# Four input buffers, loads split from the layernorm, and the normalizing step on VectorE, in a transformer block

## The diff under test

The input buffer `xa` grows from two tiles to four, with a semaphore for each. The chain of a tile, until now one function that emits load, statistics and normalizing step, is split in a load part and a layernorm part. In the projections the loads of the next group are emitted after step 3 and its layernorms after step 9 (before: both after step 11). In the MLP the loads of the next group's first four tiles are emitted after step 16; at the start of a group the last four tiles' loads and layernorms come as two runs of four, with the transposes behind each run (before: chain and transposes tile by tile). The normalizing step becomes one VectorE instruction, `(x - mean) * rstd`, in place of a small VectorE instruction for `-mean * rstd` and a ScalarE activation. The bias row `bq` loses its own buffer and lives in `kbufs`; it is loaded and cast again before the second sequence, through `xa`, and the first load of keys waits for the last value projection. `chain_p3` is split like `chain_p1`, and the transposes with their copies become `p3_transp`. The semaphore `misc` leaves the fences.

```diff
-    xa = sb("xa", [128, 2 * 1024], F32)
+    xa = sb("xa", [128, 4 * 1024], F32)
-    bq = sb("bq", [1, E3], BF16)
+    bq = kbufs[0:1, 0:E3]
...
     for s in range(NSEQ):
+        if s > 0:
+            bqf2 = xa.bitcast(F32)[0:1, 0:E3]
+            bl2 = ("misc", P.em(syn, lambda e, o=bqf2,
+                                in2=bqkv.rearrange("(a e) -> a e", a=1):
+                                e.dma_start(out=o, in_=in2),
+                                inc="misc", amt=16))
+            bq_tok = P.em(act, lambda e, o=bq, i=bqf2:
+                          e.activation(out=o, in_=i, func=AF.Copy),
+                          waits=[bl2], inc="act")
+            bq_gate = ("act", bq_tok)
...
-        def chain_p1(tile):
+        def chain_p1_load(tile):
+            sl4 = tile % 4
+            xsrc = xa[:, sl4 * 1024:(sl4 + 1) * 1024]
+            lsem = ("lda", "ldb", "ldc", "ldd")[sl4]
+            load_tok[tile] = (lsem, P.em(
+                syn, lambda e, o=xsrc, i=t_in[s, tile * 128:(tile + 1) * 128, :]:
+                e.dma_start(out=o, in_=i),
+                waits=[apply_tok.get(tile - 4), dbg_gate.get(tile - 2),
+                       bq_gate if tile < 4 else None],
+                inc=lsem, amt=16))
+
+        def chain_p1_ln(tile):
+            sl4 = tile % 4
+            r = tile % 2
...
             ag, rs = ln_stats(r, xsrc, extra)
-            nm = P.em(dve, lambda e, o=st_negmr(r), i=st_mean(r), r2=st_rstd(r):
-                      e.scalar_tensor_tensor(out=o, in0=i, scalar=-1.0, in1=r2,
-                                             op0=ALU.mult, op1=ALU.mult),
-                      waits=[("act", rs), ("dve", ag)], inc="dve")
-            ap_ = P.em(act, lambda e, o=lo, i=xsrc, sc=st_rstd(r), b=st_negmr(r):
-                       e.activation(out=o, in_=i, func=AF.Identity,
-                                    scale=sc, bias=b),
-                       waits=[("dve", nm), ("act", rs),
+            ap_ = P.em(dve, lambda e, o=lo, i=xsrc, m=st_mean(r), rr=st_rstd(r):
+                       e.tensor_scalar(out=o, in0=i, scalar1=m, scalar2=rr,
+                                       op0=ALU.subtract, op1=ALU.mult),
+                       waits=[("act", rs), ("dve", ag),
                               ("pe", transp_tok.get(tile - 4))],
-                       inc="act")
+                       inc="dve")
...
-                if e_ == 11 and g + 1 < NG1:
+                if e_ == 3 and g + 1 < NG1:
                     for tl in range(4 * (g + 1), 4 * (g + 1) + 4):
-                        chain_p1(tl)
+                        chain_p1_load(tl)
+                if e_ == 9 and g + 1 < NG1:
+                    for tl in range(4 * (g + 1), 4 * (g + 1) + 4):
+                        chain_p1_ln(tl)
...
-                               ("ksr", ks_relay[si])],
+                               ("ksr", ks_relay[si]),
+                               ("pe", vlast_tok[NG1 - 1]
+                                if (b == 0 and si == 0) else None)],
...
         for g in range(NG3):
-            for j in range(8):
-                if (g, j) not in apply3_tok:
-                    chain_p3(g, j)
...
+            for j in range(4):
+                if (g, j) not in load3_tok:
+                    chain_p3_load(g, j)
+            for j in range(4):
+                if (g, j) not in apply3_tok:
+                    chain_p3_ln(g, j)
+            for j in range(4, 8):
+                chain_p3_load(g, j)
+            for j in range(4):
+                p3_transp(g, j)
+            for j in range(4, 8):
+                chain_p3_ln(g, j)
+            for j in range(4, 8):
+                p3_transp(g, j)
...
+                if h == 16 and g + 1 < NG3:
+                    for jn in range(4):
+                        chain_p3_load(g + 1, jn)
                 if h == 23:
                     gu_last[g] = mm
                     if g + 1 < NG3:
                         for jn in range(4):
-                            chain_p3(g + 1, jn)
+                            chain_p3_ln(g + 1, jn)
```

More of the change, by code:

```diff
@@ L20 @@
 SEMS = ("pe", "act", "dve", "pool",
-        "lda", "ldb", "wla", "wlb", "qa", "qb", "ka", "kb", "xba", "xbb",
+        "lda", "ldb", "ldc", "ldd",
+        "wla", "wlb", "qa", "qb", "ka", "kb", "xba", "xbb",
         "sxa", "sxb", "qt", "ks", "misc", "psa", "psb", "qtr", "ksr")
@@ L50 @@
     FENCE_SEMS = ("pe", "act", "dve", "pool", "sxa", "sxb", "qt", "ks",
-                  "psa", "psb", "misc")
+                  "psa", "psb")
     def fence(self):
@@ L229, in build_nc @@
     for s in range(NSEQ):
+        if s > 0:
[8 more added lines that the diff above has]
+            bq_gate = ("act", bq_tok)
+        else:
+            bq_gate = ("act", bq_tok)
         p1s = contextlib.ExitStack()
@@ L267, in wload @@
                                 waits=[free], inc=wsem, amt=16))
-        def chain_p1(tile):
-            sl = tile % 2
+        def chain_p1_load(tile):
             sl4 = tile % 4
-            r = sl
-            xsrc = xa[:, sl * 1024:(sl + 1) * 1024]
-            lo = lnout[:, sl4 * 1024:(sl4 + 1) * 1024]
[L275 to L281, removed]
+            xsrc = xa[:, sl4 * 1024:(sl4 + 1) * 1024]
[6 more added lines that the diff above has]
+                inc=lsem, amt=16))
@@ L282, in chain_p1 @@
+        def chain_p1_ln(tile):
+            sl4 = tile % 4
+            r = tile % 2
+            xsrc = xa[:, sl4 * 1024:(sl4 + 1) * 1024]
+            lo = lnout[:, sl4 * 1024:(sl4 + 1) * 1024]
             rl = ring_last.get(r)
-            extra = [lt] + ([("act", rl[0]), ("dve", rl[1])] if rl else [])
+            extra = [load_tok[tile]] + ([("act", rl[0]), ("dve", rl[1])]
+                                        if rl else [])
             ag, rs = ln_stats(r, xsrc, extra)
-            nm = P.em(dve, lambda e, o=st_negmr(r), i=st_mean(r), r2=st_rstd(r):
-                      e.scalar_tensor_tensor(out=o, in0=i, scalar=-1.0, in1=r2,
-                                             op0=ALU.mult, op1=ALU.mult),
-                      waits=[("act", rs), ("dve", ag)], inc="dve")
@@ L293, in chain_p1 @@
                               ("pe", transp_tok.get(tile - 4))],
-                       inc="act")
-            apply_tok[tile] = ap_
-            ring_last[r] = (ap_, nm)
+                       inc="dve")
+            apply_tok[tile] = ("dve", ap_)
+            ring_last[r] = (rs, ap_)
+        load_tok = {}
         for tile in range(4):
-            chain_p1(tile)
+            chain_p1_load(tile)
+        for tile in range(4):
+            chain_p1_ln(tile)
         for g in range(NG1):
@@ L315, in build_nc @@
                               e.transpose(out=o, in_=i, identity=ident[:]),
-                              waits=[("act", ap_), ("dve", copy_tok.get(tile - 2))],
+                              waits=[ap_, ("dve", copy_tok.get(tile - 2))],
                               inc="pe" if c == 7 else None)
@@ L686, in build_nc, with chain_p3_load, chain_p3_ln @@
         gu_last, dn_last = {}, {}
-        def chain_p3(g, j):
+        load3_tok = {}
+        def chain_p3_load(g, j):
             tile = 8 * g + j
-            sl = j % 2
             sl4 = j % 4
-            r = sl
-            xsrc = xa[:, sl * 1024:(sl + 1) * 1024]
-            lo = lnout[:, sl4 * 1024:(sl4 + 1) * 1024]
[L695 to L703, removed]
+            xsrc = xa[:, sl4 * 1024:(sl4 + 1) * 1024]
+            lsem = ("lda", "ldb", "ldc", "ldd")[sl4]
+            xw = [apply3_tok.get((g, j - 4), apply3_tok.get((g - 1, j + 4))),
+                  xn_dma[(tile // 4, tile % 4)]]
+            if g == 0 and j < 4:
+                xw.append(apply_tok.get(28 + j))
+            load3_tok[(g, j)] = (lsem, P.em(
+                syn, lambda e, o=xsrc, i=xnew[s][tile]:
+                e.dma_start(out=o, in_=i), waits=xw, inc=lsem, amt=16))
+        def chain_p3_ln(g, j):
+            sl4 = j % 4
+            r = j % 2
+            xsrc = xa[:, sl4 * 1024:(sl4 + 1) * 1024]
+            lo = lnout[:, sl4 * 1024:(sl4 + 1) * 1024]
             rl = ring_last.get(r)
-            extra = [lt] + ([("act", rl[0]), ("dve", rl[1])] if rl else [])
+            extra = [load3_tok[(g, j)]] + ([("act", rl[0]), ("dve", rl[1])]
+                                           if rl else [])
             ag, rs = ln_stats(r, xsrc, extra)
[L707 to L711, removed]
+            aw = [("act", rs), ("dve", ag),
                   ("pe", transp3_tok.get((g, j - 4),
@@ L715, in chain_p3, with p3_transp @@
                 aw.append(("pe", transp_tok[28 + j]))
[L716 to L723, removed]
-            for j in range(8):
-                if (g, j) not in apply3_tok:
-                    chain_p3(g, j)
+            ap_ = P.em(dve, lambda e, o=lo, i=xsrc, m=st_mean(r), rr=st_rstd(r):
+                       e.tensor_scalar(out=o, in0=i, scalar1=m, scalar2=rr,
+                                       op0=ALU.subtract, op1=ALU.mult),
```

(11 more changed lines are left out.)

## The program it belongs to

```python
x = x + _layernorm(attention(_layernorm(x), W_qkv, b_qkv))
x = x + _layernorm(ffn(_layernorm(x), w_gate, w_up, w_down))
# attention: qkv = x @ W_qkv.T + b_qkv; softmax(Q @ K.T / 32) @ V, one head of 1024
# ffn: h = silu(x @ wg.T) * (x @ wu.T); h @ wd.T, weights int32 * (1/127), hidden 3072
# x: 16 sequences x 4096 x 1024, float32
```

## Baseline

| | |
|---|---|
| time, median of 2 runs | 6493.72 us (6454.99 to 6532.46) |
| the profiled execution's own time | 6347.62 us |
| its span (slowest of 8 cores; 6321.4 to 6346.0) | 6346.0 us |
| TensorE matmuls busy | 5112.2 us, 81% |
| VectorE / ScalarE / GpSimd busy | 1233.1 / 1342.6 / 265.1 us |
| data moved | 679.23 MB, mean 107 GB/s |

### One profiled run, no edit

The page is one execution under the profiler, slowest core; times in us unless marked ns, Lnnn a source line. Parts: engine busy times, 40 slices in busy tenths (PEclk is TensorE's granted clock), DMA queues, the critical chain, the costliest instruction groups (busy, mean ns, idle before and its releaser), DMA issues.

```text
span 6346.0 us, 60445 instructions; the slowest of 8 cores (6321.4 to 6346.0 us)
## 1 busy us (share of the span) xinstructions
PE 5112.2 (81%) x23492; PEld 2250.4 (35%) x23492; DVE 1233.1 (19%) x1908; ACT 1342.6 (21%) x2054; POOL 265.1 (4%) x380
## 2 busy tenths in 40 slices
PE   3366668999999598989896666899999959898988
PEld 2222223344444243434342222334443424343434
DVE  2221111111111222222222112011111122222222
ACT  3322222222221111111112222212222211111111
POOL 2200000000000000000000000000000000000000
PEclk9988889999999798989898888999999979898989
DMA  8743445334443433333324444533444343333232
GB/s 238 239 126 100 120 117 124 104 93 110 111 119 80 119 73 93 80 87 80 89 75 128 106 113 119 133 93 100 113 113 106 87 114 79 92 79 89 80 87 73
DMA packets 739802, 679.23 MB, mean 107 GB/s; under 512 B 411841, under 2 KB 657601, under 8 KB 739521
## 3 DMA queue, kind: packets, MB, share of 16 engines
q1 hardware_dynamic: 702914, 549.52, 35.7%
q0 software_dynamic: 36608, 125.85, 5.5%
HBM read 549.47 MB, written 125.83 MB: 106 GB/s over the span
## 4 chain that ended last, share of the span: by engine, by line
PE 71%; DMA 16%; DVE 5%; ACT 3%; issue 3%; SPq 1%; DVEq 0%; ACTq 0%; POOL 0%; POOLq 0%
PE s0pav L550 7%; PE s1pav L550 7%; PE s1pd L846 5%; DMA kbufs<-kscr 5%; PE s0pd L846 5%; PE s1pg L780 5%; PE s0pg L780 5%; PE s0pu L794 5%; PE s1pu L794 5%; PE s0psc L633 5%; PE s1psc L633 5%; PE s0pqk L341 4%; PE s1pqk L341 4%; DMA wbufs<-wqkvT 4%; DMA xa<-t 3%
## 5 line engine op out<-in xcount | busy, mean ns | idle before, releaser
L633 PE MATMUL s0psc<-qarena,kbufs 128*128 128x512 bf16 x2048 | 449.0, 379 | 31.5 <-DMA kbufs<-kscr 27.0
L633 PE MATMUL s1psc<-qarena,kbufs 128*128 128x512 bf16 x2048 | 448.6, 379 | 30.6 <-DMA kbufs<-kscr 26.9
L550 PE MATMUL s0pav<-varena,parena 128*128 128x512 bf16 x2048 | 459.4, 388 | 0.0
L550 PE MATMUL s1pav<-varena,parena 128*128 128x512 bf16 x2048 | 457.3, 387 | 0.0
L341 PE MATMUL s0pqk<-parena,wbufs 128*128 128x512 bf16 x1024 | 271.1, 412 | 177.0 <-ACT parena L354 137.4
L341 PE MATMUL s1pqk<-parena,wbufs 128*128 128x512 bf16 x1024 | 269.5, 411 | 174.7 <-ACT parena L354 136.1
L780 PE MATMUL s1pg<-varena,wbufs 128*128 128x512 bf16 x1536 | 356.5, 386 | 4.2 <-DVE varena L748 4.2
L780 PE MATMUL s0pg<-varena,wbufs 128*128 128x512 bf16 x1536 | 354.8, 385 | 4.2 <-DVE varena L748 4.2
L794 PE MATMUL s0pu<-varena,wbufs 128*128 128x512 bf16 x1536 | 347.2, 379 | 0.0
L794 PE MATMUL s1pu<-varena,wbufs 128*128 128x512 bf16 x1536 | 347.2, 379 | 0.0
L132 DVE BATCH_NORM_STATS2 stats<-evac 128x6 f32<-128x512 f32 x128 | 88.9, 695 | 1134.5 <-ACT evac L564 722.4
(11 more groups left out here) (127 smaller groups left out, 4559.0 us busy)
## 6 DMA issues: line engine op xcount, KB each, us to landing
wbufs<-wgT SPq DMA_DIRECT2D x96, 512.0 KB, 4.4
wbufs<-wuT SPq DMA_DIRECT2D x96, 512.0 KB, 6.1
xa<-t SPq DMA_DIRECT2D x64, 512.0 KB, 3.9
xb<-t SPq DMA_DIRECT2D x64, 512.0 KB, 5.3
xnew<-evac POOLq DMA_DIRECT2D x64, 512.0 KB, 4.5
xa<-xnew SPq DMA_DIRECT2D x64, 512.0 KB, 4.2
xb<-xnew SPq DMA_DIRECT2D x64, 512.0 KB, 4.4
out<-evac POOLq DMA_DIRECT2D x64, 512.0 KB, 4.6
```

Source lines behind the costliest of these rows:

```text
L550: e.matmul(out=o, lhsT=l, rhs=rr, start=st, stop=sp),
L633: e.matmul(out=o, lhsT=l, rhs=rr, start=st, stop=sp),
```

## A guess before measuring

TensorE was taken to set the end, with nearly every wait that matters its own. Savings of 120 + 66 + 12 + 8 - 17, about 190 us, gave 6158 and 6304 us from two starts; forecast 6280 us, range 6130 to 6380.

## Measured

The kernel now needs 3.7% less time.

The changed kernel takes 0.9631 of the time before, with a 95% interval of 0.9584 to 0.9678. In some executions the cores of one die or both run at a lower granted clock whatever the kernel, and since the two timed runs before (6454.99 and 6532.46 us) are taken for such by their length, all times and core spans compared from here on are of executions, or of dies, in which that did not happen. Side by side, the kernel before then took 6343 to 6408 us (four of six under 6352) and the changed one 6118 to 6136 us; the profiled executions took 6347.62 and 6129.29 us. The median span of a core is 6336 us before and 6106 us after.

A forecast was written before the change was run, and what follows sets the result against it.

The forecast's parts named there:

- The starting point: Whole kernel: about 190 us taken from the profiled 6347.6 us and the timed 6493.7 us, giving 6158 and 6304 us.
- The projections' term: Projections: TensorE's wait of 19.6 us per group for evictions behind the layernorm chain shrinks by 8.5 us, 14 times, 120 us.
- MLP group starts: MLP: four chains and a tail of copies save about 7 us per group, 13 in the first, 66 us in both sequences.
- Wait before the down projection: MLP: TensorE's wait for the last gated tile shrinks by perhaps 2 us, six times, 12 us.
- First groups: The first groups may give 8 us.
- Costs: Bias row in the key buffer: later key loads cost about 5 us per sequence, reloading the bias 7 us; 17 us together.
- The move to VectorE: Layernorm chains: normalizing on VectorE, 3.27 us per tile, so four tiles in a row take about 13.5 us.
- The way to a slower kernel: Input loads queued ahead of weights cost 12 us in 14 groups, MLP gains nothing; about 6510 us; slower by over 2%: 0.04.

## Review

### Why the prediction was right in direction and too small in size

The main cause of the gain is that the input of the next group is loaded before it is needed. In the projections the layernorm of four tiles stood, on ScalarE, ahead of the copies of finished results (evictions) that TensorE waited for, and it spent 7.4 and 2.2 us of its time waiting for its own loads. With four buffers and loads issued eight steps earlier TensorE's wait fell from 19.6 to 9.3 us per group. With the early loads alone, and ScalarE still normalizing, the cores took 154 us less than before, of the 230 us of the whole change; with the loads put back late and everything else as changed they took 125 us more than with the changed kernel. The other 76 us lie in the MLP's group starts, where the waits of both sequences are 284.0 us with the early loads alone and 207.5 us in the changed kernel.

- **The starting point failed.** The prediction took 190 us from two starts, the profiled execution (6347.6 us) and the median of two timed runs (6493.7 us), and set 6280 us, with a range of 6130 to 6380, between the results 6158 and 6304. Four further executions of the kernel before took 6343 to 6352 us, like the profiled one, so only the first start was good; the changed kernel took 6118 to 6136 us, around the low end of the range. Every row of the sum came from the profiled execution, and its own time was the start that belonged to it. From there the 190 us were still short: the profiled executions differ by 218 us.
- **The projections' term was sized too small, 120 us, measured 143 us in waits.** The reasoning held: the loads have landed, the bare chain of four tiles is left, and TensorE works through two more steps of matmuls before it must wait. But from 13.5 us of chain less 4 us of such cover, which is 9.5 us, the prediction made 10 to 11 us, and took 8.5 us saved of the 19.6. 9.3 us are left and 10.2 us saved, 14 times. A tile takes 3.18 us in the chain, not 3.27, as the next statistics start before the last scaling has ended.
- **MLP group starts, predicted 66 us, measured 78 us in waits** (142.2 and 143.3 to 105.9 and 101.6 in the two sequences). The cause named, runs of four in place of tile by tile, holds: with chains and transposes tile by tile again, the kernel lost 48 us. VectorE's part in it was misjudged, as the last but one point says.
- **Wait before the down projection, predicted 12 us, measured 16 us.** It came from the loads too, as it is as short with early loads alone.
- **First groups, predicted 8 us, measured about 1 us.** The first transpose of the first sequence starts 16.7 us after the weights' last one, 16.5 us before the change; it waits for the first tile's chain in both.
- **Costs, predicted 17 us, measured 18 us**: 5.3 and 4.7 us for the keys that are no longer loaded ahead, 7.8 us for the bias row of the second sequence.
- **The sum.** 143 + 78 + 16 + 1 - 10 - 8 = 220 us, where the profiled executions differ by 218 us. Of the 30 us by which the 190 us were short, 23 are the projections' term.
- **The move to VectorE was not what it was taken for.** The prediction let it shorten the chains. With the normalizing step put back on ScalarE and all else as changed, the cores took 6077 us in the median, 29 us less than with the changed kernel. The eviction wait in the projections stayed (64.8 and 58.8 us in one trace, 64.6 and 62.1 in another, 65.0 and 65.6 in the changed kernel); the MLP of the first sequence took 1170.6 us instead of 1185.1. The instruction is shorter on VectorE (0.81 us against 1.24 us), but there it stands between the statistics of two tiles, and on ScalarE it runs beside them. The Trainium skill, "Trainium Architecture — The Big Picture", The five engines, in one table, has VectorE on trn2 up to about three times as fast as ScalarE per element at simple arithmetic. Here it is 1.5 times for the instruction, and the kernel is slower by it.
- **The way to a slower kernel did not open.** The prediction's strongest rival was that the input loads, queued ahead of a weight set, would make TensorE wait for weights. They did not: 38.5 us in the first sequence before, 36.0 us after. The time it was given, about 6510 us, is not what its stated terms add up to: 14 times 12 us and 17 us of costs on the profiled 6347.6 us are 6533 us.

The granted clock of TensorE rose from 0.922 to 0.938 in the mean of the profiled executions, and that is no second cause here: matmul busy time is 5112.2 us before and 5121.0 us after, and the waits make up the whole gain.

### What to carry to other kernels

Where a chain stands in an in-order queue ahead of work that the bottleneck waits for, first look at what the chain itself waits for: a load that starts when its data is due is paid by everyone behind it, and an earlier issue with buffers enough takes it out whole. Moving an instruction to the engine on which it is shorter helps only if that engine is not the one whose next step it delays; judge the chain's period per tile, not the instruction. Before adding up savings, settle which measured time they are to be taken from.

### What had not been expected of the hardware

In runs of four tiles the layernorm had a period of 2.55 us per tile with the scaling on ScalarE (1.24 us there) and 3.18 us with it on VectorE (0.81 us there): the longer instruction gave the shorter chain. When tiles come one by one with transpose and copy between them, it is the other way round: TensorE's waits at the MLP's group starts are 284.0 us over both sequences with ScalarE scaling and 244.3 us with VectorE scaling. The cores took 6182 and 6154 us in the median, in kernels that differ otherwise only in the place of the layernorms in the projections, two steps later in the first.
